# Softmax sums issued behind each item's values, and fewer items added on GpSimd, in a chain of four attention layers on one core

## The chip, the cores and the metric

The kernel runs on one core of a Trainium2 chip. The metric is the device time in microseconds of one execution, input in HBM to output in HBM. Three executions of the kernel before took 5100.68, 5101.54 and 5116.31 us; their median, 5101.54 us, is the number that the prediction is about.

## The reference, cut to what matters

Eight samples of 256 channels by 32 x 32 pixels (1024 tokens) go through four layers. Layers 0 and 2 are group norm, query, key and value projections, attention with 8 heads of width 32, an output projection and a residual. Layer 1 adds to such an attention a gate of small convolutions and a second attention with two heads of width 128, then a feed-forward part, a group norm and a residual. Layer 3 has one head of width 256. All of it is float32. What the change touches is the softmax of the attentions with 8 heads:

```
weight = softmax(q k^T)            # per head, 1024 x 1024
h      = weight @ v                # the "values"
# as the kernel does it:
p      = exp(scale * (q k^T - max))
h      = (p^T-weighted sum of v) / (sum of p over the keys)
```

The "sums" of this document are the last line's sum of p over the keys. They do not depend on v.

## The kernel before, in words

**The stream of work.** Every engine walks the same list, `PLAN` (built by `plan`, line 289, from the slots of `turns`, line 227). A slot is an attention together with a "between": the projections, norms and residual that lead from one attention of the other half of the samples to its next one. In each of nine turns the slots are attention "0" with between "2", "2" with "1", "1" with "3", "3" with "m", "m" with "0". Kinds "0", "2" and "1" are the narrow attentions (8 heads of width 32), "m" and "3" the wide ones. At both ends of the list the other half has nothing to do, so three narrow attentions stand alone: "0" and "1" of turn 0 and "2" of turn 8. The other 21 narrow attentions run beside a between.

**A narrow attention.** It has four steps; a step is four heads by 512 queries. A step has 32 units; a unit is one score matmul (128 keys by 512 queries of one head) and its exponential. Four units, one for each of the four heads, make an item: one tile of 128 keys, held in one of four places of the buffer `probs`. A step has eight items, 0 to 7. Units run on through the attention, so unit 36 of a step is unit 4 of the next.

- PE: `score` (line 590) makes the score of a unit. Then `rest` (line 709) issues, at units 6, 10, 14 and so on of the step, the values of an item (`values_narrow`, line 626: four matmuls with 32 columns each that share the array side by side, each run as two passes, so 8 instructions); in the same places `quad` (line 689) makes four matmuls of 32 rows each for the running maxima of the next step.
- ACT: reads each score from its bank and writes the exponential into `probs` (line 908). It waits until the place is free: the values, and where they apply the sums, of the item that was there must be done (`p_used`), and the adds that read it (`p_added`, through `added_before`).
- DVE: reduces each of the four maxima of a quad (line 1011), and at the end of a step turns the sums (`turn_sums`, line 1025), inverts them (`invert`), turns them back (`turn_back`) and scales the values (`normalize`).
- POOL (GpSimd): adds items element by element into `probs_added` (line 1261), two instructions of 128x1024 for each of items 1 to `added` - 1, so that PE must sum only the total, not every item.
- SP issues all DMAs.

**Who sums what.** `added` is a list with one number for each step. Items below it are added by POOL, and PE sums the total with one matmul against a matrix of ones; items from it on are summed by PE one by one into the same bank. Each is again four matmuls of 32 columns in two passes (`sums`, line 617). `ADDED` is 6; where a between runs beside, `beside` (line 83) puts 7 into steps 0, 2 and 3 of "0" and steps 1 and 2 of "2".

**When.** `after_step` (line 380) gives the units of the end of a step. In the kernel before, PE issues at unit 34, right behind the values of item 7, the sums of all items that POOL does not add and of the total (`sums_narrow`, line 641, which waits for `p_added` before the total). DVE turns at unit 35, inverts and turns back at 36 and scales at 37.

**Banks.** PSUM has eight banks. `take` (line 569) gives each new tile the bank that was given longest ago among those not held, and waits until its last reader is done. Held are: the values of a step until unit 37, the sums from their first matmul until DVE's turn, the four maxima of a quad until their units, and the tiles of the between.

**Order by hand.** `stages` (line 181) lists the events of a between by the unit at which each comes due; `unit("sa2", ...)` in line 191 places the 3 x 3 convolution of layer 1, which runs beside attention "2". The post-norm's residual ("res", lines 1290 to 1294, four adds on POOL) falls into step 1 of attention "0".

Of the kernel before, what the change touches and what calls it, by code (L numbers as in the profile page):

```python
# [27 lines left out]
EARLY_QUADS = 3  # L28
TAIL = 13
BANKS = 8  # L30
ADDED, ADDED_BESIDE = 6, 7

RESIDENT = [("sa1", 192), ("sa2", 96), ("sa3", 128), ("ident", P), ("gmean", P)]
for _n in ("0", "pre", "norm", "post", "2", "3"):
# [26 lines left out]
class Attention:  # L61


    def __init__(self, kind, turn, sample):
        self.kind, self.turn, self.sample = kind, turn, sample
        self.wide = kind in "m3"
        self.ctiles = 2 if kind == "3" else 1
        self.steps = 2 if kind == "3" else 4
        self.per = 8 if self.wide else 32
        self.units = self.steps * self.per  # L70

        self.added = [ADDED] * self.steps
        self.maxima = QT * NH * (1 if self.wide else GROUP)
        self.cols = QT if self.wide else GROUP * QT

        self.scale = 1.0 / float(np.sqrt({"m": 4 * P, "3": C}.get(kind, D)))
        self.dst = {"0": "a", "1": "a", "m": "o", "2": "x", "3": "m"}[kind]
        self.ring = {"0": 0, "2": 1, "1": 2}.get(kind, 0)
# [2 lines left out]
        return 0 if self.kind == "3" else s // NH  # L81

    def beside(self, between):
        for s in {"0": (0, 2, 3), "2": (1, 2)}.get(self.kind, ()) if between is not None else ():
            self.added[s] = ADDED_BESIDE

    def adds(self, s):

# [19 lines left out]
def tile(name, i, parts, at, step=1.0, out=1.5):  # L108

    return [(at + k * step, name, (i, k)) for k in range(parts)] + [(at + (parts - 1) * step + out, name + " out", i)]  # L110


def each(name, items, at, step=1.0):
    return [(at + k * step, name, i) for k, i in enumerate(items)]


def norm(name, at, lag, src, dst, one=1, late=4.0):

    return [(at, "aggr", name), (at + lag, "mean", name), (at + lag + one, "mean out", name),
            (at + 2 * lag + one, "var", name), (at + 2 * lag + 2 * one, "var out", name),  # L120
            (at + 2 * lag + 3 * one, "coef", name)] + \
        each("apply", [(name, src, dst) + q for q in QUARTERS], at + 2 * lag + 3 * one + late, late / 4.4)


def unit(name, i, parts, at, step=1.0, out=1.5):

    last = at + (parts - 1) * step + out
    return tile(name, i, parts, at, step, out) + [(last + 0.8, name + " one", i), (last + 1.9, name + " mix", i)]
# [52 lines left out]
def stages(kind, alone=False):  # L181


    if kind == "0":
        out = each("stats", [("f",) + q for q in QUARTERS], 0.2, 0.4) + norm("0", 2.0, 1.1, "f", "x", 0.4, 1.4) + \
            projections(group(0), 9.4, 0.45) + stacks(12.2, 1.1) + values(13.4, 0.6) + \
            projections(group(1), 24.0, 0.45) + narrow_start(14.2, 27.4, 27.9, 1.3)
    elif kind == "1":
        out = proj("1") + norm("pre", 21, 2.5, "e", "a") + each("pos", QUARTERS, 34.8, 1) + [(39, "border", 0)] + \
            each("stats", [("a",) + q for q in QUARTERS], 41.5, 1.5) + unit("sa1", 0, 2, 43.5) + unit("sa1", 1, 2, 47.5) + \  # L190
            norm("norm", 50.2, 2.5, "a", "o") + unit("sa2", 0, 3, 56) + unit("sa2", 1, 3, 59.5) + \
            tile("sa3", 0, 1, 65.6) + tile("sa3", 1, 1, 69.1) + [(67.9, "sa3 one", 0), (71.4, "sa3 one", 1)] + \
            each("spatial", QUARTERS, 71.8, 1)
        out = [(at + (3.2 if name == "apply" and i[0] == "norm" else 0), name, i) for at, name, i in out]
        out += projections(group(0), 74.1, 1) + stacks(82.5, 2.1) + values(84.1, 2) + projections(group(1), 109.1, 1.7) + \
            narrow_start(87, 120.5, 118, 4)
    elif kind == "m":
        out = projections(group(0)[2:] + group(1)[2:], 1, 0.4) + projections(group(0)[:2] + group(1)[:2], 4.4, 0.4) + \
            values(8, 0.4) + each("max", WMAX, 9.3, 0.4) + [(13.2, "cols", 0)]
    elif kind == "2":  # L200
        out = []
        halves = [(nh, m) for nh in range(NH) for m in range(CT)]
        for i, at in zip(halves, (2.1, 6.7, 11.3, 17.6)):
            out += unit("ff1", i, 4, at, 1.2)
        for i, at in zip(halves, (15.9, 22.6, 25.7, 28.1)):
            out += tile("ffo", i, 2, at, 1.2)
            out.append((at + 3.2, "stats", ("o",) + i[::-1]))
        out += norm("post", 33.3, 2.5, "o", "o") + each("res", QUARTERS, 45.8, 1.2) + \
            each("stats", [("x",) + q for q in QUARTERS], 53, 1.5) + norm("2", 59.5, 2.3, "x", "m") + \
            projections(group(0), 78.6, 1) + stacks(87, 1.8) + values(88.6, 1.9) + projections(group(1), 110.1, 1.6) + \  # L210
            narrow_start(87, 121.5, 118, 4)
    else:
        out = proj("3") + norm("3", 21, 2.5, "m", "x") + values(40.1, 1.6) + \
            projections(group(0)[2:] + group(1)[2:], 64.5, 2) + projections(group(0)[:2] + group(1)[:2], 97, 1.4) + \
            each("max", WMAX, 111, 1) + [(121, "cols", 0)]
    if alone:
        out = [e for e in out if not (e[1][0] in "qk" and e[1][1:] in ("", " out", " low") and
                                      (e[2][0] if e[1][1:] else e[2][0][0]) == 1)]
    out.sort(key=lambda e: e[0])

    names = [name for _, name, _ in out]
    made = [k for k, n in enumerate(names) if n in "qk"]
    assert not made or max([k for k, n in enumerate(names) if n == "apply"] + [-1]) < made[0]
    return out
# [154 lines left out]

def after_step(att, u, what):  # L380

    off = ((11, 12, 12, 13, 14) if att.wide else (34, 35, 36, 36, 37))[what]
    s, r = divmod(u - off, att.per)
    return s if r == 0 and 0 <= s < att.steps else None


def items_at(att, u):
# [25 lines left out]
def build_program(nc, x, pos, resident, stream, fold, out):  # L413
    ctx = ExitStack()
    with ctx:
# [146 lines left out]
        def _(pe):  # L562
# [63 lines left out]
            def values_narrow(att, s, i):  # L626
                until_read(pe, ("score", att.index, 32 * s + 4 * i + 3))
                key = ("av", att.index, s)
                if i == 0:
                    take(key, True)  # L630
                bank, probs = PS[tiles[key][0]], narrow_probs(att, s, i)
                for j in range(GROUP):
                    h = GROUP * att.head(s) + j
                    ins = mm(bank[D * j:D * j + D, :], VT[:, att.index % 2, i, D * h:D * h + D], probs[:, j, :],
                             i == 0, i == 7, tile_position=(0, D * j))
                if i < att.added[s]:
                    ins.then_inc(p_used, 1)
                if i == 7:
                    ins.then_inc(filling(key), 1)
# [69 lines left out]
            def rest(att, u):  # L709
                if att.wide:  # L710
                    for s, p in maxima_at(att, u):
                        maximum(att, s, p)
                s = after_step(att, u, SUMMED)
                if s is not None and att.wide:
                    sums_wide(att, s)
                for s, i in items_at(att, u):
                    if att.wide:
                        values_wide(att, s, i)
                    else:
                        values_narrow(att, s, i)  # L720
                s = after_step(att, u, SUMMED)
                if s is not None and not att.wide:

                    for part in range(9 - att.added[s]):
                        sums_narrow(att, s, part)
                four = quads_at(att, u)
                if four is not None:
                    quad(att, *four)
                if not att.wide:
                    for s, p in maxima_at(att, u):  # L730
                        maximum(att, s, p)
                s = columns_at(att, u)
                if s is not None:
                    columns(att, s)

                s = after_step(att, u, TURNED)
                if s is not None:
                    give(("sums", att.index, s))
                s = after_step(att, u, NORMED)
                if s is not None:  # L740
                    for name in ("av", "av2")[:att.ctiles]:
                        give((name, att.index, s))
# [49 lines left out]
            for event, it, i in PLAN:  # L792
# [29 lines left out]
                elif event == "sa1":  # L822
                    nh, part = i
# [4 lines left out]
                elif event == "sa2":  # L828
                    nh, part = i
# [40 lines left out]
                elif event == "v":  # L870
                    four, part = i
# [645 lines left out]
```

## Time and profile before

| | |
|---|---|
| median of three executions | 5101.54 us (5100.68 to 5116.31) |
| the profiled execution's own time | 5115.33 us |
| its span, first to last instruction | 5113.5 us |
| PE busy | 4808.0 us (94%) |
| DVE, POOL, ACT busy | 3027.6 us (59%), 3031.0 us (59%), 2410.8 us (47%) |
| mean granted TensorE clock | 0.963 of full speed |
| sums of single items on PE | 157 items, 1256 instructions |
| adds of narrow items on POOL | 1030 instructions of 128x1024 |

A busy share is an average over the whole span; where an engine waits inside a stage is seen in the timeline and in the list of waits. In a timeline row the first number is the start in microseconds from the start of the span, the second the length from the first start to the last end of a merged run of like instructions, then engine, line, operation, tiles and count; a bracket holds the idle time of that engine ahead of the row and what ended it.

### The profile page before, as it was taken

What the parts mean: (1) busy time and instruction counts of PE and PEld (TensorE: products, weight loads), DVE (VectorE), ACT (ScalarE), POOL (GpSimd) and SP (SyncE); (2) the same over time, 40 slices, a digit from 0 to 9 for tenths busy, and PEclk for the clock granted to TensorE, in tenths of its full rate; (3) what the DMA queues carried; (4) which work ended last, traced back from release to release, by engine and by line L of the source; (5) the groups of instructions that cost most, each with busy time, mean ns of one, the idle gap of its engine ahead of it and who ended that gap; (6) DMA issues with size and microseconds to landing.
All of it is one profiled execution on the core that took longest, in us unless ns stands there. A gap on an engine that the chain in (4) does not pass through costs nothing. (4 is left out here: it accounts for less than half of the span.)

```text
span 5113.5 us, 62532 instructions
## 1 busy us (share of the span) xinstructions
PE 4808.0 (94%) x21736; PEld 2227.6 (44%) x21736; DVE 3027.6 (59%) x5400; ACT 2410.8 (47%) x4321; POOL 3031.0 (59%) x1719
## 2 busy tenths in 40 slices
PE   7789999999999999999999999999999999999887
PEld 3235334553335533464334633346334553335434
DVE  6455677366773667636675467645677366773462
ACT  3352555435563456624555245542565435553251
POOL 3472677447873478635776357763677437864361
PEclk8899999999999999999999999999999999999999
DMA  3111212021210221102220112201122021210110
GB/s 90 31 35 45 56 43 56 21 56 46 58 35 21 73 47 44 38 28 65 57 47 20 42 50 61 56 8 48 50 55 57 17 60 47 49 44 11 29 38 13
DMA packets 105141, 223.39 MB, mean 44 GB/s; under 512 B 31616, under 2 KB 33920, under 8 KB 104704
## 3 DMA queue, kind: packets, MB, share of 16 engines
q1 hardware_dynamic: 104832, 219.39, 16.7%
q8 instruction: 179, 2.93, 0.3%
q14 instruction: 130, 1.06, 0.1%
HBM read 56.47 MB, written 8.39 MB: 13 GB/s over the span
## 5 line engine op out<-in xcount | busy, mean ns | idle before, releaser
L908 ACT ACTIVATE probs<-bank 128x512 f32<-128x512 f32 x3456 | 1929.5, 599 | 2308.2 <-PE bank L564 2273.4
L1011 DVE TENSOR_REDUCE max_cols<-bank 128x1 f32<-128x512 f32 x3456 | 2186.6, 680 | 1214.2 <-PE bank L564 1207.4
L1261 POOL TENSOR_TENSOR probs_added<-probs_added,probs 128x1024 f32<-128x1024 f32 x838 | 1960.4, 2377 | 55.4 <-ACT probs L908 55.0
L564 PE MATMUL bank<-q_stack,k_stack 97*128 97x512 f32 (+1 forms) x3584 | 1664.6, 519 | 77.2 <-DVE max_cols L1011 30.6
L564 PE MATMUL bank<-probs,v_tokens 128*32 128x512 f32 (+1 forms) x7168 | 1350.9, 625 | 10.3 <-ACT probs L908 8.8
L564 PEld LDWEIGHTS bank<-q_stack,k_stack 97*128 97x128 f32 (+1 forms) x3584 | 659.8, 193 | 767.6 <-issue 394.4
L1261 POOL TENSOR_TENSOR probs_added<-probs 128x1024 f32<-128x1024 f32 x192 | 454.0, 2369 | 839.3 <-ACT probs L908 836.8
L564 PE MATMUL bank<-act,weight_stream 128*128 128x512 f32 x1792 | 930.6, 619 | 16.5 <-issue 6.9
L1248 POOL TENSOR_TENSOR probs_added<-probs_added,probs 128x512 f32<-128x512 f32 x288 | 368.2, 1278 | 625.9 <-ACT probs L908 624.7
L564 PEld LDWEIGHTS bank<-probs,v_tokens 128*32 128x32 f32 (+1 forms) x7168 | 316.3, 121 | 411.5 <-issue 287.2
L564 PEld LDWEIGHTS bank<-act,weight_stream 128*128 128x128 f32 x1792 | 326.1, 194 | 337.2 <-issue 299.3
L564 PE MATMUL bank<-high_parts 32*128 32x512 f32 x3072 | 405.7, 516 | 69.2 <-DVE max_cols L1011 49.6
L564 PEld LDWEIGHTS bank<-high_parts 32*128 32x128 f32 x3072 | 157.8, 189 | 662.1 <-issue 605.0
L1248 POOL TENSOR_TENSOR probs_added<-probs 128x512 f32<-128x512 f32 x48 | 61.1, 1272 | 361.2 <-ACT probs L908 284.6
L564 PE MATMUL bank<-weight_stream,act 128*128 128x256 f32 x1024 | 268.6, 390 | 1.4 <-DVE max_cols L1011 1.4
L564 PE MATMUL bank<-k_stack 128*128 128x512 f32 x512 | 263.1, 556 | 4.2 <-DMA neg_row<-neg_max_t 3.5
L1033 DVE STREAM_TRANSPOSE sums_turned<-bank 128x512 f32<-128x512 f32 x144 | 102.0, 709 | 261.7 <-PE bank L564 261.7
L564 PEld LDWEIGHTS bank<-weight_stream,act 128*128 128x128 f32 x1024 | 183.9, 189 | 102.3 <-issue 78.0
L564 PE MATMUL bank<-q_stack 128*128 128x512 f32 x512 | 204.1, 455 | 3.0 <-DMA neg_row<-neg_max_t 2.1
L918 ACT ACTIVATE act<-act,gn_shift,gn_scale 128x512 f32<-128x512 f32 x192 | 150.1, 809 | 74.7 <-POOL gn_shift L1279 74.7
L564 PE MATMUL bank<-probs_added,ones 128*32 128x512 f32 (+1 forms) x864 | 152.3, 608 | 23.5 <-POOL probs_added L1261 23.5
L1165 DVE SCALAR_TENSOR_TENSOR low_parts<-bank,weights,high_parts 128x512 fp32r<-128x512 f32 x128 | 94.9, 742 | 119.1 <-ACT high_parts L977 119.0
(84 smaller groups left out, 2868.2 us busy)
## 6 DMA issues: line engine op xcount, KB each, us to landing
k_stack<-high_parts SPq DMA_DIRECT2D x384, 128.0 KB, 2.4
q_stack<-high_parts SPq DMA_DIRECT2D x768, 64.0 KB, 2.0
weight_stream<-stream_dram SPq DMA_DIRECT2D x32, 768.0 KB, 4.3
k_stack<-low_parts SPq DMA_DIRECT2D x192, 128.0 KB, 2.4
q_stack<-low_parts SPq DMA_DIRECT2D x384, 64.0 KB, 2.0
act<-x_dram SPq DMA_DIRECT2D x8, 1024.0 KB, 6.4
act<-pos_dram SPq DMA_DIRECT2D x8, 1024.0 KB, 5.4
weight_stream<-stream_dram SPq DMA_DIRECT2D x16, 512.0 KB, 3.8
```

Of the source, the lines that this page charges most:

```text
L564: return nc.tensor.matmul(dst, lhsT, rhs, start=start, stop=stop, **kw)
L908: act.activation(PR[:, PLACE[m], j, :], bank[:, :], ACT.Exp, scale=att.scale).then_inc(reading(key), 1)
L918: act.activation(act_buf(it.turn, dst)[:, t, half(nh)], act_buf(it.turn, src)[:, t, half(nh)], ACT.Identity, scale=GA[:, t:t + 1], bias=GS ...
L1011: dve.tensor_reduce(cols[:, kh, j, qt:qt + 1], bank[:, :], AX.X, ALU.max).then_inc(reading(key), 1)
L1033: dve.transpose(RT[:, :], bank[:, :]).then_inc(reading(key), 1)
L1165: dve.scalar_tensor_tensor(out=low, in0=bank[:, :], scalar=bias, in1=high.bitcast(F32), op0=ALU.add, op1=ALU.subtract).then_inc(reading(ke ...
L1248: pool.tensor_tensor(ADD[:, slot, :], one, two, ALU.add).then_inc(p_added, 1)
L1261: pool.tensor_tensor(ADD[:, js, :], one, two, ALU.add).then_inc(p_added, 1)
```

## The change

The sums of an item that PE sums itself come right behind the values of that item, and the total's sum comes at unit 36 of a step (at 34 still in the last step of an attention). DVE's four instructions then all come at unit 37 (in the last step at 36, 36, 36 and 37). The numbers of items that POOL adds are tables: "0" goes from 7, 6, 7, 7 to 7, 5, 7, 7; "2" (6, 7, 7, 6) and "1" (6, 6, 6, 6) keep what they had; the three attentions that stand alone go from 6, 6, 6, 6 to 5, 5, 5, 4. The two tiles of the 3 x 3 convolution start at units 57.2 and 60.6, not 56 and 59.5.

```
-ADDED, ADDED_BESIDE = 6, 7
+ADDED = {"0": (7, 5, 7, 7), "2": (6, 7, 7, 6), "1": (6, 6, 6, 6)}
+ADDED_ALONE = (5, 5, 5, 4)
...
-        self.added = [ADDED] * self.steps
...
     def beside(self, between):
-        for s in {"0": (0, 2, 3), "2": (1, 2)}.get(self.kind, ()) if between is not None else ():
-            self.added[s] = ADDED_BESIDE
+        self.added = ADDED_ALONE if between is None else ADDED.get(self.kind)
...
-            norm("norm", 50.2, 2.5, "a", "o") + unit("sa2", 0, 3, 56) + unit("sa2", 1, 3, 59.5) + \
+            norm("norm", 50.2, 2.5, "a", "o") + unit("sa2", 0, 3, 57.2) + unit("sa2", 1, 3, 60.6) + \
...
 def after_step(att, u, what):
-    off = ((11, 12, 12, 13, 14) if att.wide else (34, 35, 36, 36, 37))[what]
-    s, r = divmod(u - off, att.per)
-    return s if r == 0 and 0 <= s < att.steps else None
+    for s in range(att.steps):
+        ends = (11, 12, 12, 13, 14) if att.wide else (36, 37, 37, 37, 37) if s + 1 < att.steps else (34, 36, 36, 36, 37)
+        if u == att.per * s + ends[what]:
+            return s
+    return None
...
                         values_narrow(att, s, i)
+                        if i >= att.added[s]:
+                            sums_narrow(att, s, i - att.added[s])
                 s = after_step(att, u, SUMMED)
                 if s is not None and not att.wide:
-                    for part in range(9 - att.added[s]):
-                        sums_narrow(att, s, part)
+                    sums_narrow(att, s, 8 - att.added[s])
```

## Rows read from the trace of the kernel before

**Rows 1.** The page: busy us of each engine (share of the span), instructions.
```profile
PE 4808.0 (94%) x21736; PEld 2227.6 (44%) x21736; DVE 3027.6 (59%) x5400; ACT 2410.8 (47%) x4321; POOL 3031.0 (59%) x1719
```

**Rows 2.** PE's waits, whole span: waited for, us in total, times, longest us.
```profile
PE bank L564 <- POOL probs_added L1261: 23.5, 8, 4.3
```

**Rows 3.** PE's waits in the first, second and third lone narrow attention, with tails.
```profile
PE bank L564 <- POOL probs_added L1261: 7.5, 2, 4.3
PE bank L564 <- ACT probs L908: 1.6, 1, 1.6
...
PE bank L564 <- POOL probs_added L1261: 7.2, 3, 3.2
PE bank L564 <- ACT probs L908: 2.0, 1, 2.0
...
PE bank L564 <- POOL probs_added L1261: 8.8, 3, 4.3
```

**Rows 4.** Timeline of POOL, lone attention "1", step 2.
```profile
329.13 2.36 POOL L1261 TENSOR_TENSOR probs_added<-probs 128x1024 f32<-128x1024 f32 x1 [3.68 <-ACT probs L908]
...
334.60 18.70 POOL L1261 TENSOR_TENSOR probs_added<-probs_added,probs 128x1024 f32<-128x1024 f32 x8
```

**Rows 5.** Timeline of PE at the end of that step.
```profile
353.36 1.54 PE L564 MATMUL bank<-probs_added,ones 128*32 128x512 f32 x8 [3.19 <-POOL probs_added L1261]
```

**Rows 6.** Stretches: us, busy of PE, PEld, DVE, ACT, POOL (count), clock, DMA.
```profile
353.80:357.20 3.40, 3.40 (x16) 1.36 (x12) 2.09 (x4) 1.55 (x4) 0.00 (x0) 0.50 0.00 0
4965.20:4968.60 3.40, 3.40 (x16) 1.36 (x12) 2.37 (x4) 2.08 (x4) 0.88 (x1) 0.50 0.00 0
1203.80:1213.90 10.10, 9.17 (x35) 3.74 (x39) 5.03 (x14) 2.79 (x5) 5.60 (x3) 0.50 0.01 2
```

**Rows 7.** Timeline of PE, lone attention "1": units 22 to 34.
```profile
288.85 0.49 PE L564 MATMUL bank<-q_stack,k_stack 97*128 97x512 f32 x1
289.28 1.06 PE L564 MATMUL bank<-probs,v_tokens 128*32 128x512 f32 x8
290.27 0.51 PE L564 MATMUL bank<-high_parts 32*128 32x512 f32 x4
290.71 1.33 PE L564 MATMUL bank<-q_stack,k_stack 97*128 97x512 f32 x4
291.97 1.06 PE L564 MATMUL bank<-probs,v_tokens 128*32 128x512 f32 x8
...
295.95 1.90 PE L564 MATMUL bank<-probs,ones 128*32 128x512 f32 x16
297.67 1.04 PE L564 MATMUL bank<-probs_added,ones 128*32 128x512 f32 x8
```

**Rows 8.** Timeline of PE, attention "1" beside "3", turn 2: step 0 into 1.
```profile
1476.76 0.51 PE L564 MATMUL bank<-high_parts 32*128 32x512 f32 x4 [0.27 <-ACT probs L908]
1477.92 1.10 PE L564 MATMUL bank<-q_stack,k_stack 97*128 97x512 f32 x2 [0.66 <-DVE max_cols L1011]
```

**Rows 9.** Timeline of DVE in the same place, from the first turn to the scaling.
```profile
1475.11 0.70 DVE L1033 STREAM_TRANSPOSE sums_turned<-bank 128x512 f32<-128x512 f32 x1
...
1477.79 0.67 DVE L1056 TENSOR_TENSOR act<-bank,sums_turned 128x512 f32<-128x512 f32 x1
```

**Rows 10.** Timeline of PE, attention "0" beside "2", turn 2: step 0 into 1.
```profile
1176.99 1.10 PE L564 MATMUL bank<-q_stack,k_stack 97*128 97x512 f32 x3 [0.29 <-DVE max_cols L1011]
...
1180.38 0.50 PE L564 MATMUL bank<-high_parts 32*128 32x512 f32 x4 [1.01 <-DVE group_mean L1140]
```

**Rows 11.** The same attention, step 1: timeline of POOL, then of PE.
```profile
1202.43 6.97 POOL L1261 TENSOR_TENSOR probs_added<-probs_added,probs 128x1024 f32<-128x1024 f32 x3
1217.58 0.19 POOL L1272 TENSOR_TENSOR group_mean<-group_mean,weights 128x2 f32<-128x2 f32 x1 [8.18 <-DVE var_eps L1144]
...
1204.73 0.56 PE L564 MATMUL bank<-mean_var,weights 128*128 128x2 f32 x2 [2.32 <-DVE mean_var L1124]
```

**Rows 12.** Timeline of PE, attention "2" beside "1", turn 2: step 1 into 2.
```profile
1365.27 0.85 PE L564 MATMUL bank<-q_stack,k_stack 97*128 97x512 f32 x2 [0.34 <-DVE max_cols L1011]
```

## The prediction

> **What bounds the kernel now.** I read the busy times first: PE is busy for 94% of the span, the other engines for 47 to 59% [rows 1]. So an instruction added to PE costs about its length unless it falls into one of PE's waits, and only PE's waits can be won back. Next I read the list of PE's waits. The change speaks to the wait for POOL's adds: 23.5 us in 8 pieces over the whole span [rows 2]. Asked for by stretch, the three narrow attentions that stand alone have 7.5, 7.2 and 8.8 us, which is all 23.5 [rows 3]; beside a between, PE never waits for these adds. The timeline shows why. In a lone attention POOL starts on a step at 329.13 and ends its ten adds at 334.60 + 18.70 = 353.30 without a pause in the last eight [rows 4]; PE takes the total at 353.36 after standing for 3.19 us [rows 5]. An item costs POOL 18.70 / 4 = 4.7 us, and PE needs less than that for four units. Last I read the clock of single stretches: right after such waits the granted clock stands at 0.50, that is 1.2 GHz and not 2.4, for 3.4 us, at 353.8 and 4965.2 and, in the first lone attention, once more [rows 6].
>
> **The lone attentions: fewer items on POOL.** Five, five, five and four items instead of six take 5 items off POOL in each of three attentions, 30 adds, and give PE 15 sums. The price of a sum: two items' sums run from 295.95 to 297.67, so 0.86 us each [rows 7], 15 x 0.86 = 12.9 us on PE, all on the path. What goes: POOL needs 4 items x 4.7 = 19 us for a step, starts as at 329.13 and is through by 348.5; PE stood ready at 353.36 - 3.19 = 350.2, and comes two units later from now on. So the whole 23.5 us goes. The next thing that could be late is DVE's turn, which I price below. PE's single waits for ACT of 1.6 and 2.0 us [rows 3] come where ACT waits for a place of `probs` that POOL still reads; they go too, 3.6 us (a like one in the third I leave uncounted). The three stretches at half clock [rows 6] give back half of 3.4 us each, 5.1 us. Together -32.2 + 12.9 = -19.3 us.
>
> **The total's sum stands by itself.** It moves from unit 34, where it was the last of a run of 32-column matmuls, to unit 36, between two scores. That happens in 3 steps of each of 24 narrow attentions, 72 times; the fourth keeps unit 34. Price from rows 7: a run of values alone takes 290.27 - 289.28 = 0.99 us where two passes inside a run take 0.86, so 0.13 at its end. Ahead of it, a score holds 289.28 - 288.85 = 0.43 us; four scores take 291.97 - 290.71 = 1.26, the last of them 0.43, so 0.28 for the others and 0.15 more for the one before a run. Together 0.28 us. Lone: 9 x 0.28 = 2.5; beside a between: 63 x 0.28 = 17.6. It could cost nothing where PE waits at that place anyway, so the bounds are 0 and 20.1; I take all of it, since scores are due on both sides. The Trainium skill, "TensorEngine Tiling (Array Packing)", section Key Properties, says that a change of tiling mode drains TensorE. By it every one of the 72 places pays; the rows agree, 0.13 and 0.15 at the two ends.
>
> **The burst at unit 34 is spread.** Sums that stay on PE move from unit 34 to behind their item (unit 26, 30 or 34); same instructions, same total, 0 net. What changes is what follows. Before, PE's burst starves DVE of maxima, then DVE turns, inverts, turns back and scales between 1475.11 and 1478.46 with maxima in between [rows 9], and the next quad and score wait 0.27 and 0.66 us [rows 8]. Now the quad of unit 34 comes at least one sum earlier, DVE is through its four maxima when the total arrives, and its four instructions run as one block at unit 37 (0.70 and 0.67 us for the first and the last). Behind them in its queue are the maxima of unit 38, which PE's next quad needs only at unit 42. So I hold 0.93 us gone in "1" and "2" at step 0 (same pattern in both), and in "0" 0.29 + 1.01 [rows 10], as the mean's read on DVE now comes ahead of the block and not behind the turn: (0.93 + 0.93 + 1.30) x 7 turns = 22.1 us. Bounds: nothing gone, 0, and 26 with other waits of this size. I keep 22.1, as each is released by DVE or ACT in the shadow of the burst.
>
> **Step 1 of "0", five items.** POOL loses two adds of the three that run from 1202.43 [rows 11]. They stand behind the residual's adds, so the residual comes no earlier; behind them POOL stands idle for 8.18 us, so nothing is won there. PE gets 7 x 0.86 = 6.0 us, at unit 58, just ahead of the mean for which it waits 2.32 us on DVE's statistics of the residual: hidden, 0. If that cover were gone, +6.0.
>
> **The rest.** The convolution moves about one unit (1.2 us) behind; its matmuls, two tanh and adds on ACT, DVE's product pass no other event of their chain, the next reader is due three units later, and no DMA of SP is issued or passed by it: 0. Waiting for the total at unit 36 holds PE's later scores and quads only if POOL is late, and beside a between it never is. POOL's first add of the next step waits for the old total: it needs units 36 and 37 exponentiated anyway, so 0. In the last step DVE turns one unit later and scales at the same one: 0. ACT's places of items 5 to 7 come free earlier: 0 or a gain. "2", "1" and three steps of "0" keep their numbers.
>
> **The sum.** Lone -19.3 + 2.5 = -16.8; beside -22.1 + 17.6 = -4.5; together -21.3 us. The profiled execution took 5115.3 us, 13.8 more than the median; against it the sum is 5094.0, and against the median, which I forecast, 5101.5 - 21.3 = 5080.2, say **5080 us**. A measurement of this kernel can tell about 0.3%, 15 us, from no change.
>
> **Rivals.** (1) *The clock stays up beside a between too.* In step 1 of "0" it stands at 0.50 for 10.1 us after the 2.32 us wait [rows 6, 11]. The sums of item 5 fill 0.86 us of that wait. Were the half-clock stretch to go in all 7 turns, 7 x 5.05 = 35 us more: 5045. For it: the lone stretches fell only after waits. Against: 1.5 us of the wait stay. (2) *Every drain is paid and nothing comes back beside.* The waits of rows 8 and 10 just move to the block on DVE: -16.8 + 17.6 = +0.8, 5102, no change. For it: DVE's work is the same, only later. The rule of the Trainium skill in "TensorEngine Tiling (Array Packing)", Key Properties, taken by itself, ends here. (3) *Slower: banks run short.* The sums now hold a bank from unit 26 to 34 on until 37, before only from 34 to 35. At a place where they are held today, a score waits 0.34 us for a maximum's bank [rows 12]. Extra quads or units 35 to 37 under that hold: 56 + 84 = 140 places beside a between (one or two quads more in each step with six or five items, one run of scores in each of 84 steps). At 0.34 it is +47.6: 5101.5 - 21.3 + 47.6 = 5128. It decides the sign from 21.3 / 140 = 0.15 us a place. Against it: seven of eight banks are rarely held at once, and following the rule of `take` most tiles still fall on a bank whose last tile is as old as before.
>
> **How the numbers follow.** Forecast 0.53, clock 0.13, nothing back 0.22, banks 0.12. Faster by over 0.3%: the clock case and 0.48 of the forecast's 0.53, 0.61; the rest of the forecast and the second rival, 0.27, within; slower 0.12. Range: the forecast's own spread is 5066 to 5096 (drains free, -20; cover of item 5 gone and half the waits kept, +17); it reaches on to the clock case, 5045, and to no change, 5104, and leaves the banks out.
>
> **What would show it.** Right: PE's waits for POOL fall from 23.5 us to near 0, no 0.50 clock at the ends of lone steps 2; sums of single items rise from 1256 to 1432 instructions, 128x1024 adds fall from 1030 to 986; the total's matmuls stand between scores; the waits of rows 8 and 10 are gone. Wrong: new waits for maxima or ACT at units 30 to 42, DVE's block followed by waiting quads, lone stretches still waiting for POOL, or a mean that PE reaches later than DVE gives it.

## The result, and the profile after

The kernel after takes 5098.06 us (median of 20 runs), the kernel before 5107.35 us in the same comparison (20 runs): the medians are 9.3 us, or 0.18%, apart, where 21.3 us, or 0.42%, were forecast. The ratio, which is that of the mean times, is **0.9975, 95% interval 0.9963 to 0.9986**, that is 0.25%. One of the 20 runs of after took 13941.79 us at a mean clock of 0.307; the median counts it, the ratio leaves it out. The direction is right, the size by the medians less than half of the forecast, and the difference lies within the 0.3% that one measurement can tell from no change. The profiled execution of after took 5105.42 us with a span of 5103.6 at a mean granted clock of 0.966; that of before 5115.33 us, 5113.5 and 0.963. The two traces are 9.9 us apart, so they can be set side by side.

The page of after, busy us (share of the span) of each engine, and three of its groups: busy, mean ns of one | idle before.

```profile
PE 4840.6 (95%) x21912; PEld 2221.6 (44%) x21912; DVE 3041.7 (60%) x5400; ACT 2414.5 (47%) x4321; POOL 2929.0 (57%) x1675
...
L1264 POOL TENSOR_TENSOR probs_added<-probs_added,probs 128x1024 f32<-128x1024 f32 x794 | 1858.7, 2376 | 67.3 <-ACT probs L911 66.8
...
L1264 POOL TENSOR_TENSOR probs_added<-probs 128x1024 f32<-128x1024 f32 x192 | 453.6, 2373 | 886.5 <-ACT probs L911 886.1
...
L566 PE MATMUL bank<-probs,ones 128*32 128x512 f32 x1432 | 197.3, 624 | 0.7 <-DVE max_cols L1014 0.6
```

The work moved as the diff says: 794 + 192 = 986 adds and 1432 instructions of sums. Beside [rows 1], POOL is busy 102.0 us less and PE 32.6 us more; PE's idle time in the span falls from 5113.5 - 4808.0 = 305.5 to 5103.6 - 4840.6 = 263.0, by 42.5.

**Where attentions stand alone.** PE's waits in the second of them, after (waited for: us, times, longest):

```profile
PE bank L566 <- DVE act L1059: 1.5, 2, 0.8
PE bank L566 <- DVE max_cols L1014: 0.8, 1, 0.8
PE bank L566 <- ACT probs L911: 0.7, 1, 0.7
```

The 7.2 us for POOL of [rows 3] are gone, and so are those of the other two; in the whole span of after PE has no wait for these adds. The timeline of POOL for the same step as [rows 4], after:

```profile
327.71 14.07 POOL L1264 TENSOR_TENSOR probs_added<-probs_added,probs 128x1024 f32<-128x1024 f32 x6
347.35 4.73 POOL L1264 TENSOR_TENSOR probs_added<-probs 128x1024 f32<-128x1024 f32 x2 [5.57 <-ACT probs L911]
```

and of PE at its end, where [rows 5] stood:

```profile
344.48 0.73 PE L566 MATMUL bank<-q_stack,k_stack 97*128 97x512 f32 x2
345.14 1.06 PE L566 MATMUL bank<-probs_added,ones 128*32 128x512 f32 x8
346.14 0.73 PE L566 MATMUL bank<-q_stack,k_stack 97*128 97x512 f32 x2
```

POOL is through at 341.8, PE takes the total at 345.14 between two scores without a wait, and POOL then stands idle for 5.57 us. The three stretches as a whole (columns as in [rows 6]), before and then after:

```profile
54.90:263.60 208.70, 167.17 (x777) 68.50 (x777) 110.57 (x201) 87.59 (x161) 107.31 (x59) 0.85 0.15 37
263.60:414.20 150.60, 132.23 (x660) 53.81 (x659) 77.81 (x132) 76.25 (x144) 93.57 (x40) 0.93 0.14 39
4872.70:5047.10 174.40, 146.65 (x693) 62.31 (x693) 84.61 (x148) 80.45 (x149) 95.02 (x45) 0.91 0.10 24
```

```profile
55.00:257.10 202.10, 171.18 (x817) 71.25 (x817) 110.94 (x201) 87.77 (x161) 84.03 (x49) 0.85 0.16 39
257.10:398.40 141.30, 131.88 (x700) 53.55 (x699) 78.24 (x132) 76.48 (x145) 70.35 (x30) 0.97 0.15 42
4872.70:5037.00 164.30, 147.38 (x733) 62.13 (x733) 85.19 (x148) 80.58 (x149) 71.76 (x35) 0.94 0.10 25
```

Each has 40 more PE instructions (five sums), ten fewer of POOL, and 7 to 10 us less time; the clock of the second and third rises from 0.93 and 0.91 to 0.97 and 0.94.

**Beside a between.** PE at the end of step 0 of "1" beside "3", turn 2, where [rows 8] stood, and DVE there, where [rows 9] stood:

```profile
1451.89 1.04 PE L566 MATMUL bank<-probs,ones 128*32 128x512 f32 x8
1452.87 0.50 PE L566 MATMUL bank<-high_parts 32*128 32x512 f32 x4
1453.30 0.74 PE L566 MATMUL bank<-q_stack,k_stack 97*128 97x512 f32 x2
1453.96 1.07 PE L566 MATMUL bank<-probs_added,ones 128*32 128x512 f32 x8
1454.96 0.73 PE L566 MATMUL bank<-q_stack,k_stack 97*128 97x512 f32 x2
...
1458.32 0.50 PE L566 MATMUL bank<-q_stack,k_stack 97*128 97x512 f32 x1 [0.76 <-DVE act L1059]
```

```profile
1453.40 2.48 DVE L1014 TENSOR_REDUCE max_cols<-bank 128x1 f32<-128x512 f32 x4 [1.43 <-PE bank L566]
1455.80 0.70 DVE L1036 STREAM_TRANSPOSE sums_turned<-bank 128x512 f32<-128x512 f32 x1
1456.54 0.25 DVE L1040 RECIPROCAL recip<-sums_turned 128x16 f32<-128x16 f32 x1
1456.83 0.71 DVE L1044 STREAM_TRANSPOSE sums_turned<-recip 128x512 f32<-128x512 f32 x1
1457.57 0.69 DVE L1059 TENSOR_TENSOR act<-bank,sums_turned 128x512 f32<-128x512 f32 x1
```

The total stands alone, DVE does its four instructions as one block, and the 0.27 and 0.66 us of [rows 8] are gone. In their place a score waits 0.76 us for the scaling, which is the last reader of the bank that the score is given. At the end of step 2 of "2", the maxima that stand behind the same block hold a quad that waited about 0.4 us there before:

```profile
1384.55 0.49 PE L566 MATMUL bank<-q_stack,k_stack 97*128 97x512 f32 x1
1386.32 0.50 PE L566 MATMUL bank<-high_parts 32*128 32x512 f32 x4 [1.27 <-DVE max_cols L1014]
```

Over the whole span the list of PE's waits says the same. After:

```profile
PE bank L566 <- DVE max_cols L1014: 74.3, 131, 2.1
PE bank L566 <- DVE mean_var L1127: 33.2, 19, 10.0
PE bank L566 <- ACT probs L911: 31.6, 58, 1.7
PE bank L566 <- DVE act L1059: 23.6, 48, 0.8
```

The first three lines were 82.4, 48.9 and 35.6 us before; the wait for the scaling (L1059) has grown from 1.2 us in 7 pieces to 23.6 us in 48. Then the clock. Attention "1" in turns 1, 2 and 3, columns as in [rows 6]; first before (turns 2 and 3):

```profile
1435.20:1566.20 131.00, 126.96 (x678) 54.29 (x679) 80.61 (x143) 78.42 (x145) 95.10 (x45) 1.00 0.14 35
2049.60:2180.60 131.00, 126.92 (x678) 54.24 (x679) 80.62 (x143) 78.49 (x145) 95.10 (x45) 1.00 0.14 35
```

then after (turns 1, 2, 3, and two short stretches inside turn 3):

```profile
801.30:932.90 131.60, 127.69 (x678) 53.52 (x678) 81.17 (x143) 78.52 (x146) 95.08 (x45) 1.00 0.14 35
1412.80:1546.90 134.10, 130.57 (x678) 54.46 (x679) 81.20 (x143) 78.51 (x146) 95.17 (x45) 0.97 0.14 34
2034.40:2171.50 137.10, 133.53 (x678) 55.43 (x679) 81.23 (x143) 78.62 (x145) 95.16 (x45) 0.95 0.13 34
...
2047.20:2050.60 3.40, 3.40 (x15) 1.20 (x15) 2.61 (x6) 1.12 (x4) 3.40 (x2) 0.51 0.00 0
2064.20:2074.40 10.20, 10.20 (x42) 3.71 (x37) 4.37 (x12) 2.76 (x6) 4.77 (x7) 0.50 0.01 2
```

Where the clock holds, "1" takes 0.6 us more than before. Where stretches at 0.5 (1.2 GHz, not 2.4) come in it, it takes up to 6.1 us more: 137.1 - 131.6 = 5.5 us for 3.4 + 10.2 = 13.6 us, so **0.40 us lost for each us at half clock** (0.38 to 0.46 from the turns of the other kernels in which that time varies from turn to turn).

Worked out over all turns (an attention is counted from its first exponential to the first of the next; idle is that length less PE's busy time; half clock is the time in it at 0.5), in us:

| place | length before | after less before | idle | half clock |
|---|---|---|---|---|
| three narrow attentions alone | 533.7 | -26.1 | -30.3 | -26.1 |
| the wide attention of turn 0 | 95.7 | -1.6 | -1.1 | -0.9 |
| "0" beside "2", seven turns | 1123.9 | -14.3 | -16.3 | -37.5 |
| "2" beside "1", seven turns | 1041.8 | +9.9 | +7.7 | -13.7 |
| "1" beside "3", seven turns | 917.2 | +24.5 | -2.5 | +51.2 |
| "3" | 546.6 | -3.2 | 0 | 0 |

So the lone attentions gave 26.1 us (16.8 forecast), and the places beside a between took 16.9 back (4.5 forecast as a gain; these are the last four rows, as the end of "1" falls into the stretch of "3").

### The profile page after: what moved, and what is told of

Read it like the earlier page. It is cut to its first block and busy times, and to the rows that moved or that the text cites. A ratio compares the mean times of both kernels' runs of the same rounds, so it can differ in the third digit from the quotient of the medians.

```text
span 5103.6 us, 62796 instructions
## 1 busy us (share of the span) xinstructions
PE 4840.6 (95%) x21912; PEld 2221.6 (44%) x21912; DVE 3041.7 (60%) x5400; ACT 2414.5 (47%) x4321; POOL 2929.0 (57%) x1675
## 5 line engine op out<-in xcount | busy, mean ns | idle before, releaser
L1264 POOL TENSOR_TENSOR probs_added<-probs_added,probs 128x1024 f32<-128x1024 f32 x794 | 1858.7, 2376 | 67.3 <-ACT probs L911 66.8
L566 PE MATMUL bank<-q_stack,k_stack 97*128 97x512 f32 (+1 forms) x3584 | 1684.0, 520 | 88.0 <-ACT probs L911 23.7
L566 PE MATMUL bank<-high_parts 32*128 32x512 f32 x3072 | 405.8, 516 | 57.2 <-DVE max_cols L1014 48.5
L1036 DVE STREAM_TRANSPOSE sums_turned<-bank 128x512 f32<-128x512 f32 x144 | 102.0, 708 | 232.8 <-PE bank L566 232.3
L566 PE MATMUL bank<-probs,ones 128*32 128x512 f32 x1432 | 197.3, 624 | 0.7 <-DVE max_cols L1014 0.6
```

What stands on the lines that cost most here:

```text
L566: return nc.tensor.matmul(dst, lhsT, rhs, start=start, stop=stop, **kw)
L1036: dve.transpose(RT[:, :], bank[:, :]).then_inc(reading(key), 1)
L1264: pool.tensor_tensor(ADD[:, js, :], one, two, ALU.add).then_inc(p_added, 1)
```

## The experiments

The first theory was that of the forecast: the lone tables give most of the gain, each lone-standing total costs a drain of 0.28 us, and the spread burst gives the waits at the end of a step back. The first rival was that nothing comes back beside. Ratios are to the kernel before, with 95% intervals; edits are to the kernel after where nothing else is said.

**The lone tables alone** (an edit to the kernel before; its places stay):

```
+ADDED_ALONE = (5, 5, 5, 4)
     def beside(self, between):
+        if between is None and not self.wide:
+            self.added = list(ADDED_ALONE)
```

> The kernel before with one change: the three narrow attentions that stand alone give POOL 5, 5, 5, 4 items instead of 6. Theory (the gain lies in the lone tables, the loss in the new place of the total): PE's waits for POOL's adds fall from 23.5 us to under 5, the lone attentions give back 25 us or more, all others stay as before: ratio to before about 0.995 (0.9935 to 0.9965), better than the whole change (0.9975). Rival (POOL is late by so little only because the total comes two units later): waits for POOL of 8 us or more stay, ratio 0.997 to 0.9985.

Measured: 0.9972 (0.9962 to 0.9982), 5095.88 us, a little less than was expected. PE's waits for POOL are gone, the three lone attentions are 20.9 us shorter in its trace, and "1" keeps its 131.0 us. The five lines of the tables give as much as the whole change.

**The new places alone** (tables of before in the new places, the convolution at its old units):

```
-ADDED = {"0": (7, 5, 7, 7), ...
-ADDED_ALONE = (5, 5, 5, 4)
+ADDED = {"0": (7, 6, 7, 7), ...
+ADDED_ALONE = (6, 6, 6, 6)
-... unit("sa2", 0, 3, 57.2) + unit("sa2", 1, 3, 60.6)
+... unit("sa2", 0, 3, 56) + unit("sa2", 1, 3, 59.5)
```

> The changed kernel with the numbers of items of the kernel before (6 where an attention stands alone; 7, 6, 7, 7 in attention 0) and the convolution at its old units: the new places alone. Theory: beside a between the attentions cost 10 to 20 us more than before (72 groups of the total that stand alone, at 0.28 us, and waits that come back behind the scaling); lone, POOL has two units more and its waits fall to about 10 us: ratio 0.999 to 1.003. Rival (the new places are worth something by themselves, the loss lies in the five items of attention 0): 0.996 or less.

Measured: 1.0002 (0.9991 to 1.0013), 5111.26 us. The places are worth nothing in sum. Its list of PE's waits keeps the wait for POOL and has the long one for the scaling, as after:

```profile
PE bank L566 <- DVE act L1059: 23.1, 45, 0.8
PE bank L566 <- POOL probs_added L1264: 20.5, 6, 5.2
```

**The total and DVE back at units 34 to 37** (item 6's sums stay behind their values, so the burst is one sum shorter than before):

```
-        ends = ... else (36, 37, 37, 37, 37) if s + 1 < att.steps else (34, 36, 36, 36, 37)
+        ends = ... else (34, 35, 36, 36, 37)
```

> The changed kernel with the ends of a step at the units of before (total at 34 in the run of item 7, DVE at 35, 36, 36, 37); the items' sums stay behind their values, the tables stay changed. Theory (drains of the lone-standing total): no such groups, 15 to 20 us less than the changed kernel, ratio to before 0.993 to 0.995, and the 0.77 us waits for the scaling at unit 38 are gone or turn back into waits for maxima. Rival (the sums' bank, held from their first item on, is what costs): no better than the changed kernel, 0.9965 to 0.998.

Measured: 1.0017 (1.0005 to 1.0028), 5119.64 us: slower, where the theory had a gain. Without the 72 lone-standing totals the time did not fall. Part of this is the clock: its trace has 31 us more at half clock than that of after, and "2" alone 51 more. But where the clock holds, "1" takes 132.0 us here (turn 2), 131.6 in after and 131.0 before, so there, too, nothing was won. PE at the end of step 0 of "1", turn 2, of this kernel, and then the row of the kernel before that stands ahead of [rows 8], the quad of unit 34:

```profile
1460.14 1.04 PE L566 MATMUL bank<-probs,ones 128*32 128x512 f32 x8
1461.00 1.04 PE L566 MATMUL bank<-probs_added,ones 128*32 128x512 f32 x8
1461.97 0.51 PE L566 MATMUL bank<-high_parts 32*128 32x512 f32 x4
...
1465.36 0.51 PE L566 MATMUL bank<-high_parts 32*128 32x512 f32 x4 [0.27 <-ACT probs L911]
1466.52 1.10 PE L566 MATMUL bank<-q_stack,k_stack 97*128 97x512 f32 x2 [0.66 <-DVE max_cols L1014]
```

```profile
1473.37 0.51 PE L564 MATMUL bank<-high_parts 32*128 32x512 f32 x4
```

These are the 0.27 and 0.66 us of [rows 8] again, to the hundredth, with a sum less in the burst, and both kernels have them at the same distance from the quad of unit 34: 3.39 us to the next quad, 4.55 to the score. So a shorter burst does not take them away; they follow from the quad on, with which DVE's four maxima begin.

**DVE's block spread over units 37 to 39:**

```
-        ends = ... (36, 37, 37, 37, 37) if s + 1 < att.steps ...
+        ends = ... (36, 37, 38, 38, 39) if s + 1 < att.steps ...
```

> The changed kernel with the total still at unit 36 but DVE's four instructions spread: turn at 37, invert and turn back at 38, scale at 39. Theory (drains): the groups stay, so no more than 5 us better than the changed kernel, ratio to before 0.9965 to 0.998. Rival (the block of four on DVE is what costs): its waits at units 38 and 102 go, 10 us or more better, ratio 0.995 or less.

Measured: 0.9966 (0.9949 to 0.9982), 5089.85 us; the interval holds the ratio of after. The wait at unit 38 falls from 0.76 to 0.20 us in "1" and from 0.77 to 0.11 in "2" (means of turns 2 to 6; units are named here by the exponential that ACT is at, in pairs, so PE's score is one or two further on), but 0.93 comes at unit 42 of "2" and 1.61 at unit 70 of "1". The list for the span shows where it went: waits for maxima, 74.3 us in after, are 110.8 here. That it is no slower goes with the clock, 0.974 in the mean of its timed runs and 0.968 in those of after.

**Item 7's sums by themselves at unit 35** (72 more groups of 32-column matmuls stand between scores):

```
-                        if i >= att.added[s]:
+                        if i >= att.added[s] and (i < 7 or s + 1 == att.steps):
                             sums_narrow(att, s, i - att.added[s])
+                if not att.wide and u % 32 == 3 and 0 < u // 32 < att.steps:
+                    sums_narrow(att, u // 32 - 1, 7 - att.added[u // 32 - 1])
```

> The changed kernel, but in three steps of each narrow attention the sums of item 7 do not join the run of its values at unit 34: they stand alone at unit 35. The same matmuls, 72 more groups that stand alone. Theory (each such group drains PE for about 0.28 us and scores are due around it): about 20 us more than the changed kernel, ratio to before 0.9995 to 1.003. Rival (a drain is hidden in the waits for ACT and DVE, and the loss beside a between is all waits and clock): within 5 us of the changed kernel, 0.9965 to 0.9985.

Measured: 0.9930 (0.9915 to 0.9944), 5077.19 us. By drains alone it had to be slower; it is clearly faster than after. PE, then DVE, at the end of step 0 of "1", turn 2:

```profile
1451.64 0.51 PE L566 MATMUL bank<-high_parts 32*128 32x512 f32 x4
...
1452.51 1.07 PE L566 MATMUL bank<-probs,ones 128*32 128x512 f32 x8
...
1453.93 1.06 PE L566 MATMUL bank<-probs_added,ones 128*32 128x512 f32 x8
```

```profile
1452.18 2.48 DVE L1016 TENSOR_REDUCE max_cols<-bank 128x1 f32<-128x512 f32 x4 [0.56 <-PE bank L566]
1455.14 0.72 DVE L1038 STREAM_TRANSPOSE sums_turned<-bank 128x512 f32<-128x512 f32 x1 [0.47 <-PE bank L566]
```

The quad of unit 34 no longer stands behind a sum of 0.86 us, DVE begins its maxima sooner, and here DVE waits 0.47 us for the total, where in after the total waited for DVE. PE's wait at unit 38 falls from 0.76 to 0.14 us, by more than the 0.25 us that a group standing alone costs (below). So PE's order up to unit 34 sets when DVE starts, and DVE's row of four maxima and four instructions sets when PE gets on.

The time is another matter. Where the clock holds, "1" takes 131.9 us here (turn 1) and 131.6 in after: the 0.62 us won at unit 38 are less than the 0.87 us that the three more groups add to PE's busy time (128.56 and 127.69). Its trace is 30.5 us shorter than that of after, with 19.0 us less of PE's idle time and 59 us less at half clock, some 24 us at 0.40. So most of what it gains over after goes with the clock.

**The convolution back at its old units:**

```
-... unit("sa2", 0, 3, 57.2) + unit("sa2", 1, 3, 60.6)
+... unit("sa2", 0, 3, 56) + unit("sa2", 1, 3, 59.5)
```

> The changed kernel with the 3 x 3 convolution at its old units. Theory (its new place is one of the losses: PE's waits at units 64 to 67 of attention 2 rose from 0.34 to 1.15 us, and did not where the convolution stood at its old place): those waits are 0.4 us or less, about 6 us less in 7 turns, ratio to before 0.9955 to 0.997. Rival (worth nothing): 0.997 to 0.998, waits of about 1.1 us stay.

Measured: 1.0003 (0.9988 to 1.0018), 5115.66 us. PE's waits at units 64 to 67 of "2" fall from 1.15 to 0.35 us, as was thought, and yet the time is no better than before. Its timed runs have a lower mean clock (0.9636; after 0.9681). Why the clock is lower there was not found.

**Six items in step 1 of "0":**

```
-ADDED = {"0": (7, 5, 7, 7), ...
+ADDED = {"0": (7, 6, 7, 7), ...
```

> The changed kernel with 6 items on POOL in step 1 of attention 0, as before. Theory (item 5's sums on PE stand ahead of a wait for the mean, and POOL idles anyway): within 4 us of the changed kernel, ratio to before 0.9965 to 0.9985; PE's wait for the mean grows back by about 0.8 us in each turn and the sums are 0.86 us fewer. Rival (they cost 0.86 us in each of 7 turns): 6 us less, 0.996 or lower.

Measured: 0.9979 (0.9964 to 0.9994), 5102.89 us, not to be told from after. PE's waits for the residual's statistics are 44.3 us here and 33.2 in after: the 6.0 us of sums, and more, stand in that wait.

**The kernel before twice more, and after once more** (no edit; one execution each, for the clock in "1"):

> The kernel before once more, for its trace: does attention 1 (turns 1 to 7) have stretches at half clock in another execution? In the first trace it has none, in the changed kernel's it has 51 us. Theory (the new places bring them): 0 us again, and 145 to 210 us in the attentions beside a between together. Rival (where they fall is chance, from execution to execution): 20 us or more in attention 1.

> As the look before: a third execution of the kernel before. Theory: 0 us at half clock in attention 1. Rival: 20 us or more in this one or the one before.

> The changed kernel once more, for its trace. The waits of PE are those of its first trace within 0.1 us (0.76 for the scaling at unit 38, 1.27 at unit 102 of attention 2). Theory (the new places bring the half clock in attention 1): 25 to 65 us of it there. Rival (chance): under 20 us, or more than 65.

Measured: 5115.46, 5111.06 and 5091.25 us. Attention "1" in turn 2 of the first, then in turns 2 and 3 of the last:

```profile
1438.90:1569.80 130.90, 126.83 (x678) 54.21 (x679) 80.58 (x143) 78.37 (x145) 95.07 (x45) 1.00 0.14 35
```

```profile
1408.80:1542.80 134.00, 130.48 (x678) 54.42 (x678) 81.17 (x143) 78.51 (x145) 95.23 (x45) 0.97 0.13 34
2030.30:2165.90 135.60, 132.06 (x678) 55.12 (x679) 81.25 (x143) 78.67 (x146) 95.12 (x45) 0.96 0.13 34
```

The half clock in "1" goes with the places and not with the execution: 0 us in all 42 turns of the six traces whose "1" and "2" have the old places, 27 to 61 us in each of the eight traces with new ones. The total's place and DVE's are not what brings it, as the kernel with both back at units 34 to 37 has 44.4 us, nor is the convolution's, as the two kernels with it at its old units have 44.4 and 47.8. What all eight share in "1" and "2" is that the sums of item 6 come right behind its values, four units sooner than before. In "0" the clock does not go with the places: there the second repeat of before has 27.3 us less at half clock than the first trace of before, so the -37.5 of the table need not be the change's. In "2" the three traces of before differ by 13.7 us, as much as the table's -13.7.

**The new places only where they pay:** lone attentions and "0" new, with DVE spread as above; "1" and "2" and the convolution as before.

```
+        self.spread = between is None or self.kind == "0"
...
-... unit("sa2", 0, 3, 57.2) + unit("sa2", 1, 3, 60.6)
+... unit("sa2", 0, 3, 56) + unit("sa2", 1, 3, 59.5)
...
-        ends = ... else (36, 37, 37, 37, 37) if s + 1 < att.steps else (34, 36, 36, 36, 37)
+        ends = ... else (34, 35, 36, 36, 37) if not att.spread else (36, 37, 38, 38, 39) if s + 1 < att.steps else (34, 36, 36, 36, 37)
-                        if i >= att.added[s]:
+                        if att.spread and i >= att.added[s]:
-                    sums_narrow(att, s, 8 - att.added[s])
+                    for part in range(8 - att.added[s] if att.spread else 0, 9 - att.added[s]):
+                        sums_narrow(att, s, part)
```

> The new places (total at 36, DVE spread over 37, 38, 38, 39) only for the lone attentions and attention 0; attentions 1 and 2 issue their sums as before, convolution at its old units. Theory (the new places gain in the lone attentions and in 0, and cost in 1 and 2): lone 28 to 30 us less, 0 some 8 us less or more, 1 and 2 as before: ratio to before 0.9925 to 0.995, better than any run so far. Rival (the lone tables are all there is): 0.996 to 0.9975.

Measured: 0.9924 (0.9909 to 0.9939), 5073.07 us, faster than both kernels. How much of this the places give is not settled: its timed runs have a mean clock of 0.973, those of the lone tables alone 0.966, and at 3.4 us for each 0.001 (last section) that is about 24 us, as much as the 22.8 us that it is faster than the lone tables. "1" is back at its old time, without half clock:

```profile
1413.80:1544.90 131.10, 127.01 (x678) 54.27 (x679) 80.70 (x143) 78.45 (x145) 95.11 (x45) 1.00 0.14 35
```

**Both findings together:** the kernel just shown, with item 7's sums at unit 35 and DVE's block at unit 37 wherever the places are new.

```
-        ... (36, 37, 38, 38, 39) if s + 1 < att.steps ...
+        ... (36, 37, 37, 37, 37) if s + 1 < att.steps ...
-                        if att.spread and i >= att.added[s]:
+                        if att.spread and i >= att.added[s] and (i < 7 or s + 1 == att.steps):
+                if not att.wide and att.spread and u % 32 == 3 and 0 < u // 32 < att.steps:
+                    sums_narrow(att, u // 32 - 1, 7 - att.added[u // 32 - 1])
```

> The kernel in which only the lone attentions and attention 0 have the new places, with the sums of item 7 alone at unit 35 and DVE's block at 37, in place of DVE spread to 39. Theory (what a step's end costs is set by when its last quad lets DVE begin): the 0.63 us wait at unit 40 of attention 0 goes, about 5 us less: ratio to before 0.990 to 0.993. Rival (the spread of DVE's four is what made that kernel fast): 0.994 or more.

Measured: 0.9921 (0.9905 to 0.9936), 5073.06 us. The wait that it was to remove (0.63 us at unit 40 of "0") is gone; the time is that of the kernel before it. In its trace "0" has 7.4 us less of PE's idle time than there, and 54.6 us more at half clock.

## Why the prediction missed its size, step by step

- **Lone attentions: the mechanism held, the term was too small.** POOL's 23.5 us went whole. Forecast -16.8, measured -26.1 in the trace. Idle time fell by 30.3 us (87.6 to 57.3), where -23.5 - 3.6 = -27.1 was held. Half clock fell by 26.1 us, where three stretches of 3.4 were counted: at 0.40, the price in "1", that is 10.4 us, not 5.1. The price was right: PE's busy time rose by 450.44 - 446.05 = 4.4 us, 14.8 with the clock's 10.4 taken out, against 12.9 + 2.5 = 15.4.
- **The drain: right in size.** "1" at full clock has 0.75 us more of PE's busy time than before (127.69 and 126.94, the mean of before's two rows), for three totals that now stand alone: 0.25 each, 0.28 forecast. The Trainium skill says in "TensorEngine Tiling (Array Packing)", Key Properties, that a change of tiling mode drains TensorE; these 0.25 us agree with it. But the sum by drains did not decide, as the waits move with the groups: at full clock "1" takes 131.6 us in after, 131.9 with three more groups that stand alone, and 132.0 with the totals back in their run.
- **"The burst at unit 34 is spread": this is the step that failed.** It held 22.1 us of waits gone beside a between, "as each is released by DVE or ACT in the shadow of the burst". Idle time there fell by 16.3 + 2.5 - 7.7 = 11.1 us, and 6.0 of that is item 5's sums filling a wait, so some 5 us came back (the kernel with six items there has 5.1 us less idle time beside a between than before). The named waits did go, but at the same places PE now waits 0.76, 0.77 and 0.66 us a turn in "1", "2" and "0" for the scaling's bank, where 0.93, 0.93 and 1.30 were booked as won: 6.8 us of the 22.1. The maxima behind the block add a wait of 1.27 us in "2", where 0.4 stood. The kernel with the total back at unit 34 shows that a burst shorter by a sum leaves the old waits as they were, the one with item 7's sums at unit 35 what sets them: DVE's own row of work, whose start PE's order before unit 34 sets. The prediction's own sign of being wrong, DVE's block followed by a quad that waits, is what came. The prediction had looked at what DVE delivers first and had priced the block's effect on the next quad, but not on the bank that it holds.
- **What no part foresaw: half clock in "1".** 51.2 us more of it, about 20.5 us at 0.40. With -2.5 idle and 21 drains of 0.25 (5.2) that makes 23.2 of the 24.5 us that "1" lost. It fell in "0" and "2" by as much, but there executions of one kernel differ by 27.3 and 13.7 us, so that is not put to the change's credit.
- **Step 1 of "0", five items: 0 forecast, not contradicted.** The ratios with five items and with six (0.9975 and 0.9979) cannot be told apart, but their intervals are wide enough for the 6.0 us. What speaks for the forecast is the wait for the residual's statistics, which is 11.1 us shorter with five (33.2 and 44.3).
- **The convolution: 0 forecast, not settled.** Its new units bring a wait of 0.8 us a turn in "2", yet moving it back made the kernel slower.
- **The rivals.** The second, every drain paid and nothing back, had the beside term nearest: +17.6 forecast, +16.9 measured, though by another sum, as some idle time came back and the clock in "1" took it. It was wrong on the lone term. The clock did not stay up in step 1 of "0" (the first rival): stretches at 0.5 of 6.8 to 13.7 us stand there in turn 2 and turns 3 and 4 of after. Banks (the third) cost 0.76 us at one place of a step, not 0.34 at 140, and did not turn the sign. The place was near what the rival named, its size was not.
- **The sign and the range.** 5098.06 us lies in the range, near its upper end. Some 6 us of the distance to 5080 is the start: the runs of before shown first had a median of 5101.54, those beside after 5107.35. The forecast's own spread was added up wrongly: 5080.2 less 20 is 5060, not 5066; the range's ends, 5045 and 5104, did not rest on it.

**Open:** why the new places of "1" and "2", by what they share the earlier sums of item 6, lower the clock in "1", since the short waits just ahead of those stretches (0.75 us at unit 7, 0.38 + 0.09 at unit 22) stand in both kernels; why the convolution's old units go with a lower clock; and how much of the gain of the last kernels, and of the one with item 7's sums alone, is the places' and how much the clock's, as "0" is 17.9 us shorter in one of their traces and 1.6 in the other.

## What to carry to other kernels

Before a wait is booked as won, follow the engine that releases it to the end of its own row of work, and ask which buffer that work holds and who is given it next: here the same maxima, turns and scaling stood behind every order of the sums. A rebalancing that pays in one stage should be put in that stage alone; here the lone tables alone gave as much as the whole change (0.9972 and 0.9975), and the new places alone nothing (1.0002). Look at the clock stage by stage, and run the unchanged kernel again, before a difference of a few us in one stage is called the change's.

## What the runs showed of the hardware

- Stretches at half clock depend on the order of the work and not only on its amount: "1" issues the same 678 matmuls in both kernels, and runs at 1.00 throughout in six traces and with 27 to 61 us at half clock in eight. PE had been busy up to waits of under 1 us ahead of them.
- One us at half clock cost 0.40 us of time in "1", less than the half that the prediction took. Over the timed runs the time falls with the mean clock by about 3.4 us for each 0.001 of it (lines through the timed runs of each kernel, with one slope).
- More changes between kinds of matmul need not make a kernel slower: 72 more groups of 32-column matmuls between scores, at 0.25 to 0.29 us each, came with a ratio of 0.9930 against 0.9975. Most of that goes with the clock; where the clock holds, "1" was 0.3 us longer with three more groups in it.
